# Half of a gate/up pair's exponent inversion moves from VectorE to two scaled integer passes on ScalarE

## The diff under test

In gate/up pairs, VectorE's step TA treats only the first of the two tiles of Z. ScalarE does the second in place by two passes of `Identity` on the 16-bit integers: the first scales by 1/128 with a bias of -63.5/128 and rounds to the biased exponent, the second multiplies by -128 and adds 32640. A new semaphore `a_ex` orders the two passes and lets VectorE's L589 wait for them. Down pairs keep TA on both tiles. ScalarE's order in each step of the loop changes too: `partner_max(k + 1)` stands ahead of `lift(k + 2, 0)`, in gate/up and in down pairs.

```diff
-                        zb = Z[k % 2][:].bitcast(U16)
+                        zb = Z[k % 2][:, 0:2048 if is_gu(k) else 4096].bitcast(U16)
                         h.wait_ge(v_tree, n + T1)
                         h.tensor_scalar(zb, zb, EXP_BITS, EXP_BITS, Alu.bitwise_and, Alu.bitwise_xor
                                         ).then_inc(v_tree, 1)
...
                         h.wait_ge(v_tree, TREE * k + TL)
+                        if is_gu(k):
+                            h.wait_ge(a_ex, 2 * gu_no(k))
                         h.tensor_tensor(zb, zb, bcw(LW[:]), Alu.min).then_inc(v_b, 1)
...
+                def inverse_step(k):
+
+                    z1 = Z[k % 2][:, 2048:4096].bitcast(U16)
+                    h.wait_ge(v_tree, TREE * k + T1)
+                    h.activation(z1, z1, Act.Identity, bias=down_col, scale=1.0 / 128).then_inc(a_ex, 1)
+                    h.wait_ge(a_ex, 2 * gu_no(k) - 1)
+                    h.activation(z1, z1, Act.Identity, bias=top_col, scale=-128.0).then_inc(a_ex, 1)
+
...
                 lift(0, 0)
                 lift(0, 1)
+                inverse_step(0)
                 partner_max(0)
...
+                    if k + 1 < NPAIR:
+                        if is_gu(k + 1):
+                            inverse_step(k + 1)
+                        partner_max(k + 1)
                     if k + 2 < NPAIR:
                         lift(k + 2, 0)
-                    if k + 1 < NPAIR:
-                        partner_max(k + 1)
-                    if k + 2 < NPAIR:
                         lift(k + 2, 1)
...
+    cst[:, 391] = -63.5 / 128
+    cst[:, 392] = 32640
```

More of the change, by code:

```diff
@@ L54, in build_program @@
     woT = din("woT", [D, H])
-    cst = din("cst", [128, 3 * 128 + 7])
+    cst = din("cst", [128, 3 * 128 + 9])
     wall = din("wall", [NTILE * 128, HC * 128])
@@ L77, in build_program @@
         SQT = sb("SQT", T, F32)
-        CST = sb("CST", 3 * 128 + 7, F32)
+        CST = sb("CST", 3 * 128 + 9, F32)
         ZRP = sb("ZRP", 128, F32)
@@ L82, in build_program @@
         M_sb, mask_sb, ones_sb = CST[:, 0:128], CST[:, 128:256], CST[:, 256:384]
-        z_col, gate_col, flag_col, eps_col, bits_col, cap_col, least_col = [
-            CST[:, 384 + j:385 + j] for j in range(7)]
+        z_col, gate_col, flag_col, eps_col, bits_col, cap_col, least_col, down_col, top_col = [
+            CST[:, 384 + j:385 + j] for j in range(9)]
         ps = lambda b, n=512: PS[:, b * 512: b * 512 + n]
@@ L150, in build_program @@
             sem("p_S0"), sem("p_ND"), sem("p_wo"), sem("p_sq"), sem("p_sx"))
-        a_z, a_sw, a_tw, a_p, a_s, a_ab, a_f8, a_ev = (sem("a_z"), sem("a_sw"), sem("a_tw"), sem("a_p"), sem("a_s"), sem("a_ab"),
+        a_ex, a_z, a_sw, a_tw, a_p, a_s, a_ab, a_f8, a_ev = (sem("a_ex"), sem("a_z"), sem("a_sw"), sem("a_tw"), sem("a_p"), sem("a_s"), sem("a_ab"),
                                            sem("a_f8"), sem("a_ev"))
@@ L843 @@
     wall = weight_tiles(f32(L0_ffn_w_gate), f32(L0_ffn_w_up), f32(L0_ffn_w_down))
-    cst = np.zeros((128, 3 * 128 + 7), np.float32)
+    cst = np.zeros((128, 3 * 128 + 9), np.float32)
     cst[:, 0:128] = f32(L0_attn_M)
```

## What the kernel has to compute

```python
def _quantize_mx(x, ebits, mfrac, emax_elem, max_norm):   # blocks of 32 along the last axis
    amax = max(|block|)
    sexp = clip(floor(log2(amax)) - emax_elem, -127, 127)
    q = _quantize_elem(block / 2**sexp, ebits, mfrac, max_norm) * 2**sexp   # exponent of each element, then round
...
_q_act = lambda x: _quantize_mx(x, 2, 3.0, 2.0, 7.5)
_q_w   = lambda w: _quantize_mx(w, 2, 1.0, 2.0, 6.0)
mx_linear = lambda x, w: _q_act(x) @ _q_w(w).T
inter = silu(mx_linear(x, w_gate)) * mx_linear(x, w_up)     # 2048 -> 8192
y = mx_linear(inter, w_down)                                # 8192 -> 2048
x = layernorm(x + y)
```

## Baseline

| quantity | value |
|---|---|
| time, median of 3 runs | 2153.14 us |
| profiled execution, its own time | 2162.5 us |
| span of its slowest core (core 2) | 2161.0 us |
| spans of its cores | 2123.0 to 2161.0 us |
| median span of cores 0 to 3, granted clock | 2151.8 us, 0.874 |
| median span of cores 4 to 7, granted clock | 2128.5 us, 0.882 |
| VectorE (DVE) busy | 1973.5 us, 91% |
| TensorE (PE) busy | 1548.6 us, 72% |
| ScalarE (ACT) busy | 1205.9 us, 56% |

### Its profile

The page is one execution under the profiler, slowest core; times in us unless marked ns, Lnnn a source line. Parts: engine busy times, 40 slices in busy tenths (PEclk is TensorE's granted clock), DMA queues, the critical chain, the costliest instruction groups (busy, mean ns, idle before and its releaser), DMA issues.

```text
span 2161.0 us, 21249 instructions; the slowest of 8 cores (2123.0 to 2161.0 us)
## 1 busy us (share of the span) xinstructions
PE 1548.6 (72%) x6724; PEld 689.6 (32%) x6724; DVE 1973.5 (91%) x1823; ACT 1205.9 (56%) x946; POOL 41.8 (2%) x52
## 2 busy tenths in 40 slices
PE   5765018888757899888479988875799898555660
PEld 3622003333322343333134433332334333222220
DVE  2347799999999899999999999999999999996988
ACT  2312356666656666666566766665676666643420
POOL 0000000000000000000000000000010000000000
PEclk9767559999978999999699999997999999877885
DMA  8300532344317873333167633331776333324104
GB/s 276 117 0 16 193 121 79 117 138 136 117 39 161 180 203 119 117 128 145 39 159 206 180 128 145 118 117 39 200 194 191 117 117 126 146 73 165 56 1 155
DMA packets 50366, 274.20 MB, mean 127 GB/s; under 512 B 5584, under 2 KB 5712, under 8 KB 24144
## 3 DMA queue, kind: packets, MB, share of 16 engines
q1 hardware_dynamic: 43344, 247.68, 31.9%
q0 software_dynamic: 6912, 25.17, 8.3%
HBM read 230.89 MB, written 41.94 MB: 126 GB/s over the span
## 4 chain that ended last, share of the span: by engine, by line
issue 44%; DVE 35%; PE 9%; DMA 5%; ACT 5%; DVEq 1%; SPq 1%; ACTq 0%
DVE Z L589 6%; DVE N L610 5%; DMA W<-wall 4%; DVE TR L525 4%; DVE RAW L555 3%; PE PS L327 3%; ACT P L776 2%; DVE ESW L540 2%; PE PS L299 2%; DVE N L599 1%; DVE AB L503 1%; PE PS L267 1%; DVE RAW L507 1%; DVE RAW L466 1%; SPq L188 1%
## 5 line engine op out<-in xcount | busy, mean ns | idle before, releaser
L327 PE MATMUL PS<-XQ,N 128*128 128x512 bf16 x4096 | 925.4, 388 | 242.3 <-DVE XQ L511 122.2
L327 PE MATMUL PS<-RAW,N 128*128 128x512 bf16 x2048 | 481.8, 397 | 244.0 <-DVE RAW L511 133.8
L327 PEld LDWEIGHTS PS<-XQ,N 128*128 128x128 bf16 x4096 | 403.9, 100 | 764.1 <-issue 313.8
L726 ACT ACTIVATE Z<-W 128x2048 bf16<-128x2048 bf16 x192 | 366.7, 1911 | 242.8 <-DVE N L599 152.9
L599 DVE TENSOR_TENSOR N<-W,Z 128x2048 int16<-128x2048 f32 x192 | 440.0, 2292 | 0.2 <-DVE Z L589 0.2
L776 ACT ACTIVATE P<-Z,CST 128x4096 uint16<-128x4096 uint16 x96 | 356.0, 3708 | 122.6 <-DVE Z L589 122.5
L327 PEld LDWEIGHTS PS<-RAW,N 128*128 128x128 bf16 x2048 | 204.3, 101 | 521.5 <-issue 311.1
L589 DVE TENSOR_TENSOR Z<-Z,LW 128x4096 bf16<-128x4096 bf16 x96 | 220.3, 2294 | 4.1
L610 DVE TENSOR_TENSOR N<-N,P 128x4096 bf16<-128x4096 int16 x96 | 220.2, 2294 | 0.6 <-issue 0.5
L605 DVE TENSOR_TENSOR P<-P,TW 128x4096 bf16<-128x4096 bf16 x96 | 220.1, 2293 | 0.0
L709 ACT ACTIVATE AB<-RAW 128x1024 bf16<-128x1024 bf16 x75 | 79.3, 1057 | 142.7 <-DVE RAW L555 113.8
(11 more groups left out here) (132 smaller groups left out, 862.6 us busy)
## 6 DMA issues: line engine op xcount, KB each, us to landing
W<-wall SPq DMA_DIRECT2D x192, 1024.0 KB, 5.1
acc<-SCI POOLq DMA_DIRECT2D x24, 512.0 KB, 6.7
acc<-AB POOLq DMA_DIRECT2D x24, 512.0 KB, 10.1
RAW<-xT SPq DMA_DIRECT2D x16, 512.0 KB, 20.1
W<-xP SPq DMA_DIRECT2D x8, 1024.0 KB, 6.3
acc<-RAW SPq DMA_DIRECT2D x16, 512.0 KB, 2.6
XQ<-acc SPq DMA_DIRECT2D x16, 256.0 KB, 7.2
RAW<-acc SPq DMA_DIRECT2D x16, 256.0 KB, 10.7
```

Of the source, the lines that this page charges most:

```text
L327: mm = h.matmul(ps(bank(n) + th), nt(n)[:, c * 128:(c + 1) * 128], rhs[:, th * 512:(th + 1) * 512], start=c == 0, stop=c == HC - 1)
L726: h.activation(Z[k % 2][:, t * 2048:(t + 1) * 2048], hi(W[n % NW][:]), Act.Abs, scale=1.145).then_inc(a_z, 1)
```

## Timing with the edit

The kernel now needs 1.1% less time.

The changed kernel takes 2130.31 us (median of 4 runs, 2119.05 to 2139.49) against 2152.97 us of the kernel before (4 runs): ratio 0.9889, 95% interval 0.9853 to 0.9926, so 23 us less. Timed a second time, the ratio was 0.9906 (0.9881 to 0.9930). The profiled execution took 2139.49 us with a span of 2137.9 us on its slowest core, core 2 again.

A forecast was written before the change was run, and what follows sets the result against it. The prediction took VectorE to bound the gate/up stages: 2153 us, less 35 us for half the exponent step over 64 pairs, plus 4 us taken back, gives 2122 us, range 2112 to 2140.

The forecast's parts named there:

- VectorE sets the pace of mid-stage gate/up pairs: Gate/up stages: VectorE is busy for all of the 50 us, ScalarE for 32.85 us; a pair takes 16.62 us.
- Half of the exponent step: L530 on VectorE, 1.226 us for 4096 elements: halving it saves about 0.55 us a pair, 35 us over 64 gate/up pairs.
- Two ScalarE passes of 1.91 us: Work added on ScalarE in gate/up pairs, each pass priced as the lift of the same shape: about 1.91 us.
- the 4.2 us before partner_max: ScalarE's gap from silu's end at 1004.11 to partner_max at 1008.32 just holds both passes, with the first lift moved behind.
- the rival, ScalarE as the slowest engine: Gate/up pairs: added ScalarE work stretches each of 64 pairs by 1.0 us over 16.62 us, to 2217 us; slower given 0.06.
- I take back 4 us: Stage ends and the first gate/up pairs behind down stages, which still wait for weights: 4 us of the gain deducted.

## Review

### Why the prediction was right, and where it was off

The forecast was 2122 us (2112 to 2140) against 2153; measured 2130.31. The main cause of the gain is VectorE's shorter exponent step in the gate/up pairs away from the stage changes, where the cores lost 22.6 us; at the three stage changes (each the last four down pairs and the first five gate/up pairs behind them) the change gained nothing that two profiles show.

- That VectorE sets the pace of mid-stage gate/up pairs, so that time taken from it counts in full: right. It stays busy 50.00 of 50 us, and a pair went from 16.62 to 16.08 us.
- Half of the exponent step worth 0.55 us, with 0.1 us of it that does not shrink: right, 0.534 (1218 ns whole, 684 ns half, so 0.15 us that does not shrink). This is the main cause of the measured gain: outside the stage changes the eight cores went from 1222.6 to 1200.0 us in the mean, 22.6 us less, where the whole kernel took 23 us less. With ScalarE's new order alone put into the kernel before, that part stayed at 1222.6 us.
- Two ScalarE passes of 1.91 us, taken from the lift of the same shape: 1.99 and 2.00 us. The Trainium skill, "ScalarE: Activation LUTs", section "What ACT_TABLE_LOAD costs", gives about 1990 ns for 2048 elements when the bias is a column in memory, and some 93 ns less without one; the trace agrees, with 1992 and 2002 ns for the passes and 1904 for the lift, which has no such bias.
- That the passes fit into the 4.2 us before partner_max, and the lifts behind it: right. They end 0.22 us before partner_max can start, and with both passes taken out the pairs outside the stage changes took 1198.9 instead of 1200.0 us.
- That the rival, ScalarE as the slowest engine at 2217 us, would not come about: right, ScalarE is busy 45.45 of 50 us.
- The step that was mis-sized is "I take back 4 us" for stage ends and for the first gate/up pairs that wait for weights. The stage changes gave back all of their share: 426.4 us before, 428.6 and 426.1 us after in two profiles, where 8.9 us were to be had, as the kernels before and after with the transfers that add the down results to HBM cut to 64 of 1024 columns showed (419.1 and 410.2 us). With that cut the change was worth 31.3 us over pairs 0 to 90, near the 33.6 us of the 63 exponent steps between them; with the transfers whole, 20.4 and 22.8 us. So 8.5 to 11 us, not 4, were lost to weight tiles that landed late: on one core, around the first stage change, 11.0 us a tile beside whole adding transfers, 4.9 us beside cut ones. The size is less sure than the cause: it stands on one profile of the kernel before, and the two of the changed kernel differ by 2.5 us. Where a tile is late, the pair is a loop of multiply, buffer free, transfer, lift and tree, and shorter work on VectorE only turns into a longer wait.

The prediction read the waits from core 2, and held them for a matter of a few pairs. On cores 4 to 7 hardly any such wait showed before (60.8 us on average for the four pairs 20 to 23, against 68.3 us on cores 0 to 3), and that looked like room to gain in. It was not: in the changed kernel these four cores took 65.5 us for the same pairs, cores 0 to 3 63.8 us, and the mean of all eight was the same as before. That is not VectorE asking for tiles sooner, since in pairs 20 to 22 its work is the same in both kernels. With ScalarE's new order alone put into the kernel before, cores 4 to 7 took 65.4 us too, and with the old order put back ahead of the down pairs of the changed kernel they took 60.3 us, cores 0 to 3 67.7 us. So in these profiles, one or two of each kernel, ScalarE's order goes with which cores wait, while the mean of all eight lies between 63.1 and 64.7 us in all six profiles with whole transfers. Why the old order loads cores 0 to 3 was not found. With the passes alone taken out the stage changes took 422.4 us, and with the new order alone 432.2 us, and VectorE waited for late tiles in both.

### What to carry to other kernels

Price an operation's removal stage by stage, and ask in each stage whether the loop that sets the pace contains it: where tiles come late, the time saved comes back as waiting. A new order of work on the engine that hands out the competing transfers can bring waits to cores that showed none. To see what a change is worth without a suspected contention, cut the suspected traffic in both kernels, before and after, and compare that pair. Marking every pair by one instruction and comparing stretches over all cores resolved 1 us outside the stage changes, where the medians of whole runs could not resolve 8; at the stage changes two profiles of one kernel differ by 2.5 us, so one profile does not do there.

### What the runs showed that was not expected

- The transfers that add the down results to HBM are dear for the DMA engines: 45.6% of their time for 3.14 MB in 50 us around the first stage change on one core, against 33.8% for 6.29 MB of weights, 2.7 times as much for a byte.
- With these transfers cut, all eight cores of the kernel before agreed within 0.1 us over 419 us of stage changes; with them whole they spread from 419.0 to 436.6 us in one execution.
- How long a weight tile takes goes with how early the adding transfers are issued before its buffer falls free: 7.2 us at 3.5 to 4.2 us before (144 tiles), 10.4 us at 1.15 to 1.3 us (510 tiles), in six profiles. With the transfers cut it was 5.3 and 5.5 us on average, with 4.1 and 2.1 us before. A late tile delays the evictions that ScalarE does behind its lift, so the next adding transfers are issued late as well, and waits come in runs of pairs. No run moved the issue alone, so that the lead is the cause is read from the program's order, not shown.
